# One block ahead: right factors built by ScalarE, casts in a later slot, and the layer norm of a block's first chunk issued earlier

**Trace summary.** The page is one execution under the profiler, slowest core; times in us unless marked ns, Lnnn a source line. Parts: engine busy times, 40 slices in busy tenths (PEclk is TensorE's granted clock), DMA queues, the critical chain, the costliest instruction groups (busy, mean ns, idle before and its releaser), DMA issues. The chain is left out here.

```text
span 408.6 us, 8660 instructions; the slowest of 8 cores (402.0 to 408.6 us)
## 1 busy us (share of the span) xinstructions
PE 360.8 (88%) x3160; PEld 277.8 (68%) x3160; DVE 290.2 (71%) x598; ACT 219.8 (54%) x423; POOL 221.0 (54%) x268
## 2 busy tenths in 40 slices
PE   4997979959799989899979898797998899989995
PEld 1755767847688868688757777554665677766873
DVE  2799659997787995998984666768467776734243
ACT  2356734524945439556398433366245665666662
POOL 9440433694465753856968787365234445645530
PEclk9999989997999989999999999689589999999998
DMA  7930000000001000010000100144111222222000
GB/s 194 339 106 13 2 1 2 0 2 0 2 0 53 3 0 2 0 47 9 0 2 2 51 2 14 55 151 117 41 40 39 81 77 79 81 77 83 36 2 28
DMA packets 9853, 18.72 MB, mean 46 GB/s; under 512 B 1299, under 2 KB 6164, under 8 KB 9684
## 3 DMA queue, kind: packets, MB, share of 16 engines
q1 hardware_dynamic: 9568, 17.87, 14.1%
q0 software_dynamic: 96, 0.26, 0.2%
q10 hardware_dynamic: 148, 0.04, 0.1%
HBM read 15.81 MB, written 2.36 MB: 44 GB/s over the span
## 5 line engine op out<-in xcount | busy, mean ns | idle before, releaser
L232 DVE TENSOR_REDUCE part_max<-psum 128x2 f32<-128x1024 f32 (+1 forms) x40 | 44.3, 1115 | 23.5 <-PE psum L216 16.1
L1711 POOL TENSOR_TENSOR ex_lo<-ex_raw,ex_hi 128x768 fp32r<-128x768 f32 x22 | 40.2, 1830 | 34.0 <-ACT ex_hi L1918 34.0
L1949 ACT ACTIVATE probs<-psum 128x1024 f32<-128x1024 f32 (+2 forms) x40 | 37.6, 939 | 32.3 <-PE psum L1802 20.4
L938 DVE SCALAR_TENSOR_TENSOR conv<-pre,small,conv 128x512 f32<-128x512 f32 x60 | 53.6, 947 | 0.5 <-issue 0.2
L586 POOL TENSOR_TENSOR scan<-scan,decay 128x512 f32<-128x512 f32 x16 | 28.9, 1808 | 22.5 <-DVE scan L1024 22.5
L106 PE MATMUL psum<-stage 128*128 128x512 f32 (+1 forms) x80 | 32.8, 410 | 2.3 <-DVE stage L920 1.7
L1731 POOL TENSOR_TENSOR h_lo<-gated,h_hi 128x256 fp32r<-128x256 f32 x22 | 16.2, 737 | 32.9 <-ACT h_hi L1999 30.3
L1415 PE MATMUL psum<-wo,y_gated 128*128 128x256 f32 x128 | 33.3, 407 | 0.0
L784 ACT ACTIVATE scan<-psum 128x512 f32<-128x512 f32 x32 | 19.1, 598 | 25.2 <-PE psum L1341 25.0
L108 PE MATMUL psum<-stage 128*128 128x512 f32 (+1 forms) x80 | 31.0, 387 | 0.0
L107 PE MATMUL psum<-stage 128*128 128x512 f32 (+1 forms) x80 | 30.9, 386 | 0.0
(11 more groups left out here) (289 smaller groups left out, 1047.8 us busy)
## 6 DMA issues: line engine op xcount, KB each, us to landing
ex_raw<-in_experts SPq DMA_DIRECT2D x22, 384.0 KB, 3.0
scan<-in_factors SPq DMA_DIRECT2D x1, 2048.0 KB, 16.1
x_rows<-x SPq DMA_DIRECT2D x4, 512.0 KB, 3.2
x<-in_u SPq DMA_DIRECT2D x3, 512.0 KB, 17.2
xc<-in_w_xbc SPq DMA_DIRECT2D x1, 640.0 KB, 8.0
zs<-in_w_zdt SPq DMA_DIRECT2D x1, 520.0 KB, 6.3
x<-in_u SPq DMA_DIRECT2D x2, 256.0 KB, 3.8
wo<-in_w_out SPq DMA_DIRECT2D x1, 512.0 KB, 19.0
```

Of the source, the lines that this page charges most:

```text
L232: nc.vector.tensor_reduce(s.part_max[:, p % 2, :, sp % SPH, first // BANK], s.psum[:, bank:bank + SIDES, 0:w], AX, ALU.max).then_inc(s.max ...
L938: nc.vector.scalar_tensor_tensor(conv[:, n, :], pre[:, n, w:w + BLK], conv_w[:, n, w:w + 1], conv[:, n, :], ALU.mult, ALU.add).then_inc(co ...
L1711: nc.gpsimd.tensor_tensor(w_lo[:, e % WRING, :], w_raw[:, e % RAWS, :], w_hi[:, e % WRING, :].bitcast(F32), ALU.subtract).then_inc(w_lo_re ...
L1949: nc.scalar.activation(probs[:, n % PRING, :, 0:w], psum[:, B_S:B_S + SIDES, 0:w], ACT.Exp, scale=float(DH) ** -0.5).then_inc(prob_ready, 1)
```

**Timings so far.**

| | before |
|---|---|
| median of the runs | 407.39 us (406.21 to 410.67) |
| profiled execution, its own time | 410.33 us |
| its span on the slowest core (core 6) | 408.6 us |
| spans of the 8 cores | 402.0 to 408.6 us |
| granted TensorE clock by core | 0.950 to 0.975 |
| TensorE busy | 360.8 us (88%) |
| VectorE busy | 290.2 us (71%) |
| GpSimd busy | 221.0 us (54%) |
| ScalarE busy | 219.8 us (54%) |

**Reference program.**

```python
xn = _layernorm(x)                                   # [2048, 256]
zxbcdt = xn @ W_in.T                                 # z 512, x 512, B 64, C 64, dt 8 heads
xBC = silu(conv_b + sum(xp[:, w:w + l, :] * conv_w[:, w] for w in range(4)))
Acum = cumsum(dt * A)                                # per head, within a chunk
Lmat = where(tri, exp(Acum[..., :, None] - Acum[..., None, :]), 0.0)
Y_diag = einsum('bcln,bcsn,bhcls,bcshp->bclhp', C, B, Lmat, x * dt)
Y_off = einsum('bcln,bchpn,bhcl->bclhp', C, prev_states, exp(Acum))
y = (Y_diag + Y_off + x * D) * silu(z)
y = y * rsqrt(mean(y * y) + eps) * norm_w
x = x + y @ W_out.T + einsum('btd,rde->bte', xn, factors) / sqrt(8) + bias
xn = _layernorm(x)                                   # input of attention and experts
```

**Modification.** The right factors of block 0 are made by GpSimd as before, those of blocks 1 to 3 by twelve ScalarE copies of 128 x 128, each scaled by a column. The casts of `mask_q`, `heads_b`, `wq_hi` and `wq_lo` move on GpSimd from `c == 1` to `c == 4`. For the first chunk of blocks 0 to 2, `second_scale` moves up to the end of GpSimd's work at `j == 1`, and `second_norm` moves up to directly behind the taps at `j == 1`, ahead of the next chunk's gate on VectorE. TensorE's order is unchanged.

```diff
--- before.py
+++ after.py
@@ -288,6 +288,10 @@
     return c % CH == CH - 2 and 0 <= c - 2 and c // CH + 2 < NB and c < NC
 
 
+def norm_ahead(c):
+    return c % CH == 1 and c // CH + 1 < NB
+
+
 def slots(c, place):
 
     b, j = c // CH + 1, c % CH
@@ -640,7 +644,7 @@
             pool.wait_ge(rope_in, 32)
             for c in range(NC):
                 b, j = c // CH + 1, c % CH
-                if c >= 2:
+                if c >= 2 and not norm_ahead(c - 1):
                     second_scale(c - 2)
                 if projects_first(c):
                     y_scale(c - 1)
@@ -653,8 +657,8 @@
                 if c + 1 < NC:
                     weigh(c + 1)
                 sum_squares(c)
-                if j == 1 and b < NB:
-                    spread_lines(b)
+                if norm_ahead(c):
+                    second_scale(c - 1)
                 if c == NC - 3:
 
                     pool.wait_ge(ring_act, taken_by_act("qp", 0, 0))
@@ -664,7 +668,7 @@
                     nc.gpsimd.tensor_tensor(q_parts[3], q2, cs, ALU.mult).then_inc(q_pool, 1)
                     pool.wait_ge(q_pool, 1)
                     nc.gpsimd.tensor_tensor(q_rot[:, :, DH // 2:DH], q_parts[2], q_parts[3], ALU.add).then_inc(q_pool, 1)
-                if c == 1:
+                if c == CH:
 
                     pool.wait_ge(phase2_in, 16 * 4)
                     step_over(pool, pool_passed)
@@ -787,6 +791,19 @@
                 act.wait_ge(seg_mm, 3 * n + 3)
                 wait(act, off_ready, n - 1)
                 nc.scalar.activation(off_decay[:, n % 2, :], psum[:, B_SEG, :], ACT.Exp).then_inc(l_ready, 1)
+
+            def spread_heads(b):
+
+                act.wait_ge(line_step, LINE_STEPS * b + 2)
+                act.wait_ge(seg_mm, 3 * CH * b)
+                for h in range(NH):
+                    i = nc.scalar.activation(seg_right[:, h * P:(h + 1) * P], seg_line[:].bitcast(F32), ACT.Copy, scale=seg_head[:, h:h + 1])
+                    if h % HG == HG - 1:
+                        i.then_inc(seg_ready, 1)
+                act.wait_ge(diag_set, 3)
+                for m in range(HG):
+                    i = nc.scalar.activation(off_right[:, m * P:(m + 1) * P], seg_line[:].bitcast(F32), ACT.Copy, scale=head_place[:, m:m + 1])
+                i.then_inc(right_ready, 1)
 
             def square(c):
                 act.wait_ge(gated_ready, c + 1)
@@ -864,6 +881,8 @@
                 taken(slots(c, 3))
                 if c + 2 < NC:
                     decay_exp(c + 2)
+                if j == 1 and b < NB:
+                    spread_heads(b)
                 if c == NC:
                     key_high(NB - 2)
                 if j == CH - 2 and b == NB - 1:
@@ -1188,7 +1207,7 @@
                     query_first()
                 if c == NC - 1:
                     query_low()
-                if 0 <= c - 2 < NC:
+                if 0 <= c - 2 < NC and not norm_ahead(c - 1):
                     second_norm(c - 2)
                 fills(c, 2)
                 for u in AHEAD.get((c, 2), []):
@@ -1202,6 +1221,7 @@
                     row_done(c - 1)
                     row_moments(c - 1)
                     convolve(b, [2, 3])
+                    second_norm(c - 1)
                 if beyond and j == 2:
                     first_norm(b + 1)
                 if ahead and j == 2:
```

**Forecast.** The prediction took TensorE to bound the mixer, waiting for the norm at block starts. It summed 9 us gained, less 1 for VectorE and 0.5 for added work, to about 7.5 us, giving 400 us, from 395.5 to 404.5.

**Outcome.** The kernel now needs 1.4% less time.

| | before | changed |
|---|---|---|
| median, first comparison | 407.62 us (406.21 to 410.67, 4 runs) | 402.96 us (402.51 to 403.45, 4 runs) |
| ratio, 95% interval | | 0.9864 (0.9824 to 0.9904) |
| median, second comparison | 410.16 us (407.43 to 411.63, 9 runs) | 403.31 us (402.68 to 403.64, 4 runs) |
| ratio, 95% interval | | 0.9834 (0.9794 to 0.9875) |
| spans of the 8 cores, profiled execution | 402.0 to 408.6 us | 396.8 to 401.6 us |

The kernel became faster by 4.7 us in the first comparison and by 6.9 us in the second; a third set of 25 runs of the kernel before has its median at 409.2 us, between the other two.

The account below looks back on a forecast made before the run.

Parts of the forecast that it names:

- The 7.5 us that it counted for the mixer: Forecast net gain: 9 us at the crossings, less 1 us taken back by VectorE and 0.5 us for added work.
- What bounds the kernel there: Mixer: TensorE bounds it, standing still where the change acts only for transposing a block's normalized first chunk.
- the two waits: TensorE's waits for VectorE's norm, 4.89 us in the first block and 2.01 in the second; about 4 and 2.01 removed.
- The forecast of 9 us at the crossings: Waits and lower-clock stretches at block starts: about 4 + 2 + 3 us likely gained, at most 10.8.
- The reason given for it: With GpSimd's spreading and casts out of the way, the scale is ready during the taps; transposition begins near 88.5, not 92.54.
- the faster taps as an aside: First block: the transposition could begin even sooner if the six taps run faster beside an idle GpSimd; no size given.
- What VectorE takes back: VectorE is nearly full there; its chain of gate, weights, first norm, taps and low parts takes perhaps 1 us back.
- all that is added: ScalarE's copies, a gate delayed by a little over 1 us, and casts moved to chunk 4: counted as 0.5 us.
- ScalarE's copies and the later casts: Copies take 3.4 us a block, nearly fitting ScalarE's 3.66 us idle; casts at chunk 4 precede work with slack.

**Why the prediction was right, and where it missed.**

It said 400 us, 395.5 to 404.5, against 407.39 before. Measured were 402.96 us against 407.62, and 403.31 against 410.16 when the changed kernel was timed again: faster, inside the range, some 3 us above the point. The 7.5 us that it counted for the mixer came out as 7.6, in part for another reason than the one given.

**The main cause** of the gain is that GpSimd no longer spreads the lines beside VectorE's convolution taps. VectorE sets the pace at the first and second crossing into a new block, and TensorE waits for it. With ScalarE making the factors and GpSimd repeating the spreading into a tile that nobody reads, the kernel took 407.52 us instead of 403.31 (ratio to before 0.992 and 0.983); TensorE's way from chunk 2 to chunk 15, which the change had shortened from 162.7 to 155.1 us, was back at 159.9, exactly as with the spreading truly on GpSimd. That is 4.8 of the 7.6 us. It shows on VectorE: beside the unused spreading the six taps took 6.60 us instead of 5.28 and the norm behind them 1.37 instead of 0.40, 2.3 us together, and the first crossing took 15.8 us instead of 13.4. At the third crossing the taps became shorter as well, 7.11 to 5.79 us, but there TensorE had waited only 0.21 us for the norm, and nothing was gained (12.6 us before and after).

The remaining 2.8 us are the earlier scale and norm (1.9, from the kernel with that order alone, spreading and casts left on GpSimd at their old chunk) and the later casts (0.9, from the same kernel with the casts moved, 408.40 us). These shares hold in that order of undoing: with the spreading and the casts moved and only scale and norm back in their old places the stretch was 156.3 to 156.5 us on three of four cores and the kernel took 405.03 us, so that the order is then worth 1.2 to 1.4.

**What bounds the kernel there, and the two waits: right.** TensorE had stood 4.89 and 2.01 us for the norm, and both waits went to zero; so did the stretches at the lower clock level behind them (granted clock 0.58 and 0.65 before, 1.00 after). The forecast of 9 us at the crossings came out as 6.2 + 3.9 = 10.1.

**The reason given for it: wrong in the main.** The step that failed is "the change takes the spreading and the casts out of GpSimd's way, so the scale is ready while the six taps run", with the faster taps as an aside ("or sooner"). That an early scale frees TensorE is right for the one wait, but it isn't where the time lay. A kernel whose scale and norm come early while GpSimd still spreads and casts has no wait for the norm at the crossings and takes 409.02 us against 409.2: the crossings became 5.9 us shorter, and the chunks behind them took 3.8 us back, as VectorE was still late. What the aside held was the larger part. Rows of the kernel before had shown it (core 6; the six taps of the first crossing took 6.91 us, beside GpSimd's spreading and casts):

```profile
91.06 1.34 DVE L1075 TENSOR_SCALAR xn<-x,mv,rstd 128x256 f32<-128x256 f32 x1 [0.72 <-POOL rstd L620]
...
121.15 5.09 DVE L938 SCALAR_TENSOR_TENSOR conv<-pre,small,conv 128x512 f32<-128x512 f32 x6
...
232.94 0.41 DVE L1075 TENSOR_SCALAR xn<-x,mv,rstd 128x256 f32<-128x256 f32 x1
```

Six taps of another chunk took 5.09 us while GpSimd had little to do; and the norm took 1.34 us for 256 columns at the crossing and 0.41 us at a later chunk. The Trainium skill, page "SBUF — State Buffer", section "SBUF: two separate sides", states that VectorE and GpSimd share a pair of ports as an exclusive lock, taken for a whole instruction, by a VectorE operation with two SBUF inputs against a GpSimd operation that reads SBUF. The trace agrees: a tap has two SBUF inputs, and takes 0.74 us alone and 1.53 us behind a GpSimd operation of 1.2 to 1.4 us.

**What VectorE takes back: mis-sized.** Forecast at 1 us, and 0.5 us for all that is added, it is 2.5 us: the chunks behind the two crossings grew from 13.9 to 15.3 and 15.0 us. Behind the first one TensorE waits 1.24 us for the low parts, which it didn't before, and 1.30 us instead of 0.84 for the norm of the next chunk. With scale and norm in their old places, GpSimd relieved, these chunks took 13.9 us as before and the first crossing 16.0 us instead of 13.4: part of what the early norm saves at the crossing is waited for behind it. This loss of 2.5 against 1.5 cancels the excess of the crossings, 10.1 against 9, so that the mixer's sum, 7.6 us, met the forecast of about 7.5 by two errors against each other, which is luck.

**ScalarE's copies and the later casts: right.** Twelve copies took 2.44 + 1.27 = 3.7 us against 3.4 forecast, and the next eviction of ScalarE still came after 0.40 us of waiting. The third crossing stayed at 12.6 us.

**Why 403 and not 400.** The forecast took the part behind the mixer as unchanged. It took 165.6 and 164.9 us in two profiles of the changed kernel against 164.2 before, with the same code: its length goes with how long TensorE's clock is low in it, 14 to 16 us on the cores that took 163 us and 32 us on those that took 168, and where that falls differs too (a granted clock of 0.71 from 240 to 262 us on one core after the change, 0.74 from 275 to 295 before). Unused work on TensorE that made the mixer 7.5 us longer, so that this part began as late as before, brought it to 162.9 to 164.1 us on seven of eight cores, but shortened it by only 0.6 us in the mean of the timed runs; what moves it is not settled. The other part is the kernel it is compared with: the kernel before had medians of 407.62, 409.2 and 410.16 us in three sets of runs. Against the latter two the changed kernel is 6 to 7 us faster, close to the forecast difference.

**What to carry to other kernels.**

When VectorE sets the pace, first look at what GpSimd does at that moment: the same VectorE instruction at two lengths in one trace (0.74 and 1.53 us here) is a reason to take work off GpSimd or move it in time, even if nothing waits for it. Where TensorE hardly waits for VectorE, as at the third crossing here (0.21 us), it brings nothing. ScalarE is a good place for it, provided that it has a gap there as long as the copies. And before an early scale or norm is called the gain, make the kernel with the order alone: here it gained nothing that could be measured in the time (409.02 against 409.2 us).

**What the runs showed of the hardware that was not expected.**

- VectorE and GpSimd slowed each other one instruction at a time: three taps that met the three spreading operations took 1.52 to 1.53 us each instead of 0.74, and a GpSimd sum of 128 x 1 took 0.64 us beside the taps and 0.19 us elsewhere. Even a VectorE operation with one tensor input in SBUF does it: the norm of 128 x 256 took 0.40 us alone and 1.13 to 1.37 us beside GpSimd.
- The same code behind the mixer took 163.1 to 168.3 us on the cores of one execution of the changed kernel, with TensorE's granted clock at its lower level for some 15 us of it on the shortest and 32 us on the longest. The slowest core of the profiles of the changed kernel was one with a long form, so the time holds that chance too; a gain of 7.6 us in the mixer, in the mean of the cores, showed as 4.7 us in one comparison and 6.9 in the other.
